# A selective-scan mixer with a routed expert layer: VectorE gates the sum of a channel tile behind the third group of the next tile

**Trace summary.** One profiled execution on the slowest core, in us unless ns is written; L12 is line 12 of the kernel. 1 busy time (PEld: TensorE's weight loads), 2 busy tenths in 40 slices (PEclk: granted clock), 3 DMA queues, 4 the chain that ended last, 5 costly groups with the idle time before them and its releaser, 6 DMA issues. The chain is left out here.

```text
span 3111.1 us, 27932 instructions
## 1 busy us (share of the span) xinstructions
PE 2734.4 (88%) x6880; PEld 1251.9 (40%) x6880; DVE 2182.3 (70%) x2766; ACT 1582.6 (51%) x2755; POOL 2169.4 (70%) x1142
## 2 busy tenths in 40 slices
PE   7578988988998898899889888988679998999998
PEld 3233333333333333333333333333235555666443
DVE  2498788888878897887899788789823332222666
ACT  3356656756765675676567567655321111221443
POOL 0499888888888888888888888899904444001774
PEclk9799999999999999999999999998889998999999
DMA  3422501131131113113111311300054231887542
GB/s 114 153 98 78 194 24 51 31 130 44 45 130 35 45 38 130 44 45 124 38 48 37 130 45 44 126 24 31 0 187 152 87 138 57 271 270 250 177 134 83
DMA packets 130505, 301.81 MB, mean 97 GB/s; under 512 B 22848, under 2 KB 23104, under 8 KB 125856
## 3 DMA queue, kind: packets, MB, share of 16 engines
q1 hardware_dynamic: 96928, 243.61, 23.6%
q0 software_dynamic: 25088, 39.59, 3.7%
q10 hardware_dynamic: 8320, 16.78, 1.4%
HBM read 243.05 MB, written 101.19 MB: 111 GB/s over the span
## 5 line engine op out<-in xcount | busy, mean ns | idle before, releaser
L449 POOL TENSOR_TENSOR h_buf<-dtu,b_bc 128x1024 f32<-128x1024 f32 x512 | 1201.1, 2357 | 192.5 <-PE y_p L803 180.5
L803 PE MATMUL y_p<-h_buf,ident 128*128 128x512 f32 x2048 | 1034.0, 638 | 188.1 <-POOL h_buf L459 187.7
L629 ACT ACTIVATE a_p<-dts,par 128x512 f32<-128x512 f32 x1024 | 664.0, 681 | 493.1 <-DVE h_buf L960 362.6
L803 PEld LDWEIGHTS y_p<-h_buf,ident 128*128 128x128 f32 x2048 | 398.5, 202 | 750.0 <-issue 435.5
L459 POOL TENSOR_TENSOR h_buf<-h_buf,c_bc 128x1024 f32<-128x1024 f32 x256 | 603.0, 2356 | 80.4 <-ACT state L611 50.5
L949 DVE TENSOR_TENSOR_SCAN a_p<-a_p,state,h_buf 128x512 f32<-128x512 f32 x256 | 314.8, 1276 | 52.3 <-ACT a_p L629 39.3
L949 DVE TENSOR_TENSOR_SCAN h_buf<-a_p,state,h_buf 128x512 f32<-128x512 f32 x256 | 312.3, 1268 | 51.9 <-POOL h_buf L449 42.4
L949 DVE TENSOR_TENSOR_SCAN a_p<-a_p,h_buf 128x512 f32<-128x512 f32 x256 | 299.7, 1216 | 59.5 <-ACT a_p L629 49.9
L949 DVE TENSOR_TENSOR_SCAN h_buf<-a_p,h_buf 128x512 f32<-128x512 f32 x256 | 296.7, 1206 | 62.8 <-POOL h_buf L449 61.7
L960 DVE TENSOR_TENSOR h_buf<-a_p,c_bc 128x1024 f32<-128x1024 f32 x256 | 311.9, 1218 | 3.3
L743 PE MATMUL hid_p<-xnt,wp 128*128 128x512 f32 x512 | 257.0, 629 | 26.2 <-DVE edge L923 17.6
(11 more groups left out here) (165 smaller groups left out, 3147.3 us busy)
## 6 DMA issues: line engine op xcount, KB each, us to landing
b_bc<-bc_scratch SPq DMA_DIRECT2D x64, 512.0 KB, 6.6
c_bc<-bc_scratch SPq DMA_DIRECT2D x64, 512.0 KB, 6.6
we<-in_wexp SPq DMA_DIRECT2D x32, 1024.0 KB, 6.9
wp<-in_wpack SPq DMA_DIRECT2D x66, 256.0 KB, 2.7
wg<-in_wgate SPq DMA_DIRECT2D x64, 256.0 KB, 2.6
xe_scratch<-xf ACTq DMA_DIRECT2D x8, 2048.0 KB, 7.6
xe<-xe_scratch SPq DMA_DIRECT2D x32, 512.0 KB, 4.0
ye_scratch<-yo POOLq DMA_DIRECT2D x32, 512.0 KB, 7.5
```

The costliest lines, as they stand in the source:

```text
L449: nc.gpsimd.tensor_tensor(h_buf[:, g % RING], dtu[:, e % 2, :].unsqueeze(1).to_broadcast((P, GN, CH)), b_bc[:, g * GN:(g + 1) * GN, :], AL ...
L629: nc.scalar.activation(bank_of(g, k), dts[:, e % 2, :], ACT.Exp, scale=a_neg[:, e, n:n + 1]).then_inc(a_exp, 1)
L803: mm = nc.tensor.matmul(y_p[:], ident[:], h_buf[:, g % RING, k, :], start=False, stop=(g == NG - 1 and k == GN - 1))
```

**Starting point.**

- time, median of three runs: 3121.24 us (3113.48 to 3125.44)
- the profiled execution: its time, its span: 3112.77 us, 3111.1 us
- TensorE busy in the span: 2734.4 us, 88%
- VectorE busy in the span: 2182.3 us, 70%
- GpSimd busy in the span: 2169.4 us, 70%
- ScalarE busy in the span: 1582.6 us, 51%
- first and last gate product (L966): start at 159.4 us and 2259.8 us
- mean granted TensorE clock: 0.944 of full speed

**Reference program.**

```python
proj = jnp.einsum('blh,he->bel', input_states, W_in)
hidden, gate = jnp.split(proj, 2, axis=1)
x = lax.conv_general_dilated(hidden, conv_kernel, ...)[..., :l]
hidden = jax.nn.silu(x + conv_bias[None, :, None])
hs_ble = hidden.transpose(0, 2, 1)
...
dts = jax.nn.softplus(jnp.einsum('blr,re->ble', dt, W_dt) + b_dt)
dA = jnp.exp(dts[..., None] * A[None, None])
dBu = dts[..., None] * Bm[:, :, None, :] * hs_ble[..., None]

def step(state, inp):
    a, bu, c = inp
    state = a * state + bu
    y = jnp.einsum('ben,bn->be', state.astype(dtype), c)
    return (state, y)
...
y = (scan_out + hidden * D[None, :, None]) * jax.nn.silu(gate)
return jnp.einsum('bel,eh->blh', y, W_out)
```

**Change tried.** In each slot VectorE runs the recurrences first. Before, it gated the sum of the tile before after those of group 1; now it does so after those of group 2, and so also after group 1's product with C. The last tile of a chunk is gated in the same way, in the first tile of the next chunk. All semaphore waits of the gate stay as they are.

```diff
@@ -1004,7 +1004,7 @@
                 for s in range(SLOTS):
                     e, g = divmod(s, NG)
                     scan(now, e, g)
-                    if g == 1:
+                    if g == 2:
                         if e > 0:
                             gate_y(now, e - 1)
                         elif done is not None:
```

**Estimate beforehand.** No engine was taken as saturated; waits of TensorE, VectorE and GpSimd for each other in a ring were what was left. 173 us of added TensorE idle time less 90 gave about 80 us slower: 3200 us, range 3135 to 3275.

**Effect.** Run time went up by 6.6%.

The changed kernel takes 3325.0 us (median of four runs, 3322.62 to 3330.0) against 3120.2 us before (median of four, with one run more than above): 205 us slower, a ratio of 1.066 (95% interval 1.0636 to 1.0684). The profiled execution has a span of 3321.0 us.

What follows compares the result with a forecast made beforehand.

Steps and rivals of the forecast that it cites:

- a ring of waits: While recurrences run: TensorE's sum waits for the gate, GpSimd's group 4 input term for the buffer group 0's sum frees.
- 0.85 for slower: Chance given to the changed kernel being slower, beside 0.07 for faster and 0.08 for the same.
- The delay of 3.6 us a tile: On VectorE, the product with C (1.21 us) and two recurrences (2.45 us) go ahead of the gate.
- up to 173 us: TensorE's added idle time ahead of the gate: 48 tiles times 3.6 us, at most.
- the 16 tiles in which VectorE waited for TensorE: Of 64 tiles, those where VectorE waits, 55.4 us in all; it would work instead, the gate hardly later.
- the 48 in which TensorE waited for the gate: Of 64 tiles, those where TensorE already waits for the gate, 98.7 us in all; each would pay the delay.
- slack takes in half of it: TensorE's remaining idle time and VectorE's vanished waits were given about half of the 173 us of added idle time.
- 2.2 us a tile of other idle time: TensorE's idle 3.7 us a tile less 1.5 us for the gate; said to take in part of the delay.
- VectorE's 55.4 us of waits for TensorE: Waits ahead of the gate in 16 tiles, expected to vanish as VectorE works instead; counted against the delay.
- 90 of 173 us: The part of TensorE's added idle time subtracted for its other idle time and VectorE's vanished waits.
- about 80: The net slowdown in us for the whole kernel, 173 - 90, or 1.3 us a tile.
- The argument for a time of 3100 us: Opposite case: existing waits absorb the whole delay, and VectorE's vanished 55.4 us give a third; faster had chance 0.07.

Runs made afterwards that it cites:

- with 1.7 us: The changed kernel with the gate ahead of the two recurrences of group 2, still behind group 1's product with C and its slot's side work: 3165.1 us, ratio 1.0149.

**Why the prediction was wrong.**

**The main cause.** The change makes the gate product later on VectorE, and TensorE, which may not start a tile's sum before it, stands idle for 319.1 us instead of 98.7 us. In the changed kernel this reaches the other engines through the buffers: the sum of group 0 frees the buffer of GpSimd's input term of group 4, so GpSimd's wait for TensorE rose from 180.5 to 458.7 us, nearly all of it at that one input term (80.9 to 352.8 us), and VectorE's wait for GpSimd's input terms from 104.1 to 321.8 us. A second path lies beside it: the projections that stand behind the skip term in TensorE's program come late, and ScalarE waits for them. In the changed kernel it doesn't reach VectorE as added waiting (its wait for ScalarE's decays fell from 89.3 to 51.0 us); once the buffers are out of the way it does (105.8 to 220.0 us). With eight buffers instead of four, which cuts the first path (GpSimd's idle time before its input terms was 11 to 13 us), the same move of the gate cost 119 us (3081.7 to 3200.6 us) instead of 205 us; with TensorE's first sums put behind the projections as well, the kernel with the late gate took 3093.7 us, 12 us more than the one with the early gate.

**That the gate is part of a ring of waits, and that the change is slower: right.** The prediction named both links, gate to TensorE's sum and sum to input term, and gave 0.85 for slower. Before the change this ring bounded the stage only in part: eight buffers, which open it at the input terms, gave 36 us with the gate in its old place. The change took no work away and none came: all engines run as many instructions as before, and VectorE is busy 2197 us against 2182 us.

**The delay of 3.6 us a tile: right in most tiles, too small in two of eight.** It was the product (1.21 us) and two recurrences (2.45 us), and the trace after has 3.5 us from the recurrences of group 1 to the gate in most tiles. But each chunk also has normalisation statistics in its slot 1 and a convolution in slot 17, both in the slot of group 1 and so now ahead of the gate: 6.9 us and 5.8 us there. With these moved behind the gate the changed kernel took 3287.5 us, 37 us less. So TensorE's added idle time, predicted as up to 173 us, is 220 us. Without that side work it was 173 us (271.8 less 98.7), but that it met the forecast to the microsecond is luck, as the tiles were not those of the forecast. The prediction took the 16 tiles in which VectorE waited for TensorE for the ones left beside the 48 in which TensorE waited for the gate. Told apart in the trace, 8 tiles are among both, and in 8 neither engine waited; after the change TensorE waited for the gate in 56 tiles, and VectorE for TensorE in the 8 others.

**The step that failed: that slack takes in half of it.** The prediction set TensorE's 2.2 us a tile of other idle time, and VectorE's 55.4 us of waits for TensorE, against the delay, and gave them 90 of 173 us. Measured in TensorE's time, its other idle time fell by only 42 of the 220 us that it waited more for the gate, and its matmuls, which the sum had at the old speed, took 31 us more; that leaves 210 us in the profiled executions, 205 us between the medians. The run without the side work singles this step out: there the added wait for the gate was the predicted 173 us, and the kernel took 167 us more than the 3120.2 us before, not about 80.

The 2.2 us were a mean of idle time, not slack. TensorE's wait for GpSimd's products stood mostly in the groups 2 and 5 of a tile (128 of 188 us) and stayed there (130.5 us), so it took in next to nothing. TensorE's other waits took in more only with eight buffers: there TensorE's added wait for the gate was 205 us, its wait for products fell by 56 us, and the cost was 119 us. What can take in a delay is the distance between this ring and the next longest chain, and that was small: in 49 of 62 tiles GpSimd's input term of group 4 already waited for the sum of group 0 before the change. With the gate 1.0 us later (behind the product alone) the kernel took 3148.8 us, 31 us or 0.49 us a tile more; with 1.7 us, 3165.1 us. So half was right for the first 1.7 us of delay. The two recurrences behind them cost 160 us more, and there nothing was taken in: against the kernel with 1.7 us, TensorE's wait for the gate grew by 122 us, its wait for products stayed at 165.1 us, and it was busy 36 us longer. The input term now waited in 62 of 62 tiles.

**VectorE's 55.4 us: gone, without a gain to be seen.** The prediction counted VectorE's wait for TensorE ahead of the gate among the slack. That wait fell to 9.5 us, but VectorE's waits for GpSimd's input terms in the same ring grew by 218 us. The argument for a time of 3100 us rested on this.

**Not in the prediction: TensorE's clock.** The sum has no term for it. In one tile TensorE stood idle for 8.2 us before its skip matmul; the granted clock (the share of the full clock that the throttle lets through) behind that was 0.52, nearly all of it the lower level of 1.2 GHz, and four matmuls of a sum took 3.56 us instead of 1.88 us. The Trainium skill, on the page "TensorE: Matmul & The Clock Gate", section "Part 1: The HAM clock gate", gives 1.2 GHz for an idle array and 2.4 GHz for a busy one; by that, the trace agrees, with a ratio of 1.9 for these matmuls. The slow matmuls stand exactly between the gate and the input term: the way took 2.98 us in one tile before the change, at full clock, and 5.0 to 5.6 us in the 28 tiles of the changed kernel where the clock in between was under 0.6. The mean of this way over 62 tiles went from 4.17 to 4.97 us; an estimate from that, if all of it is the clock's and reaches the end, is 50 of the 205 us. TensorE's busy time rose by 31.4 us, and all of that came with the last two recurrences: with the gate 1.0 and 1.7 us later it was 2733.0 and 2729.6 us, against 2734.4 us before. This part was read from the traces and not isolated by a run: no kernel had the delay without the idle time, so how much of the 205 us would go with a full clock stays open.

**What else stays open.** The two paths don't simply add, as a wait counts only where it ends last. With four buffers the deferral of TensorE's sums was not tried, nor was it with the early gate, so 86 us for the buffers (205 less 119) and up to 107 us for TensorE's order are what each was worth in the place where it was measured. Why TensorE's products of the groups 2 and 5 come when they do was not followed up.

**What to carry to other kernels.**

Where several engines are each almost 90% busy and wait for each other, a mean idle time per tile says little of the slack. Walk the ring from an instruction to its own next instance (here gate, skip term, sum, input term, recurrences, next gate) and compare its length with the tile; where the instruction just behind the one that moves already waits for it in most tiles, count the delay in full, beyond what a short test shows to be taken in (here half of the first 1.7 us). Before moving an instruction by a slot, list everything that stands in the slot in any iteration, and ask what the waiting engine has behind its wait in program order: giving it that work first got back 107 of 119 us with eight buffers.

**What the runs showed of the hardware.**

Here the lower clock fell on the matmuls that the other engines wait for: it came behind idle time, and so on the instructions that end a wait. The way from the gate's end to GpSimd's next input term, two skip matmuls and four sum matmuls, took 2.98 us at a granted clock of 1.00 and 5.57 us at 0.52. Before the change the granted clock on this way was 1.00 in 40 of 63 tiles and nowhere under 0.6; after it, 1.00 in 12 and under 0.6 in 28.
